# First modulation vectors by fp32 products on TensorE, with another order of the first loads

### What does this kernel compute?

```python
mod = (silu(c) @ wmod).reshape(8, 6, 1, -1)
sa, ca, ga, sb, cb, gb = (mod[:, i] for i in range(6))
ga, gb = clamp(ga), clamp(gb)        # |.| at least 0.25, sign kept
h = layernorm(x) * (1 + ca) + sa
x = x + ga * attn(h)     # silu(h@W_G) * groupnorm(retention(h@Wq, h@Wk, h@Wv)) @ W_O
h = layernorm(x) * (1 + cb) + sb
x = x + gb * ffn(h)      # act(h@W1 + b1) @ W2 + b2, widths 1024 -> 4096 -> 1024
```

### What was edited?

The constants go ahead of X on the SyncE queue, and `ones` is set by GpSimd instead of loaded. `sa` and `ca` are formed by fp32 products, one column of `silu_c` against 512 columns of the weight tile, two a tile, accumulated in PSUM; the row is copied to SBUF by VectorE and ScalarE, and eight products with one element of `ones` make columns of it. Slots of the first 16 tiles are released by TensorE. Wg comes in two column halves, the second after 14 of the 16 tiles; Wq waits for four centred tiles of Wv and Wk follows at once. VectorE does the layernorm of the first rows before the quantum arguments, and ScalarE's square root stands before its sine.

```diff
@@ constants, tiles
-    cst["ones"] = np.ones((128, 128), np.float32)
+NPE = 16
-    acc_ca = at("acc_ca", A + 8192, [128, 1024])
+    rows = at("rows", 194560, [1, 2048])
...
@@ SyncE
+                sync.dma_start(vecs[:, :], vec_h).then_inc(s_c, 16)
+                sync.dma_start(cols[:, :], cst_h["cols"]).then_inc(s_c, 16)
+                sync.dma_start(id_bf[:, :], cst_h["id_bf"]).then_inc(s_c, 16)
                 for c in range(4):
                     sync.dma_start(x0[c][:, :], X_h[c * 128:(c + 1) * 128, :]).then_inc(s_x0[c], 16)
                 for i, (kind, k) in enumerate(STREAM):
                     if prev_in_slot[i] is not None:
-                        sync.wait_ge(s_cons, prev_in_slot[i] + 1)
+                        if prev_in_slot[i] < NPE:
+                            sync.wait_ge(s_pcons, prev_in_slot[i] + 1)
+                        else:
+                            sync.wait_ge(s_cons, prev_in_slot[i] + 1 - NPE)
@@ GpSimd
-                attn_weight(wg, Wg_h, s_w["wg"])
-                gpsimd.wait_ge(s_cons, ITEM[("sa", 7)] + 1)
+                gpsimd.memset(ones[:, :], 1.0).then_inc(s_ones, 1)
+                for half in range(2):
+                    if half == 1:
+                        gpsimd.wait_ge(s_pcons, NPE - 2)
+                    for dk in range(8):
+                        gpsimd.dma_start(wg[:, dk, half * 512:(half + 1) * 512],
+                                         Wg_h[dk * 128:(dk + 1) * 128, half * 512:(half + 1) * 512]
+                                         ).then_inc(s_wg[half], 16)
+                gpsimd.wait_ge(s_cons, 4)
                 attn_weight(wq, Wq_h, s_w["wq"])
-                gpsimd.wait_ge(s_cons, ITEM[("ca", 7)] + 1)
                 attn_weight(wk, Wk_h, s_w["wk"])
@@ TensorE, vg
-                    if t == 0 and j == 0:
-                        tensor.wait_ge(s_w["wg"], 128)
+                    if t == 0 and j in (0, 4):
+                        tensor.wait_ge(s_wg[j // 4], 128)
@@ TensorE
+                def mod_first(v, k):
+
+                    i = 8 * v + k
+                    tensor.wait_ge(s_ld[slot_of[i]], 16 * (use_of[i] + 1))
+                    for half in range(2):
+                        mm = tensor.matmul(psum[4 + 2 * v + half][0:1, :], silu_c[:, k:k + 1],
+                                           slots[slot_of[i]][:, half * 512:(half + 1) * 512],
+                                           start=(k == 0), stop=(k == 7))
+                    mm.then_inc(s_pcons, 1)
+
+                def mod_first_columns(v):
+                    tensor.wait_ge(s_rowd, v + 1)
+                    tensor.wait_ge(s_rowa, v + 1)
+                    for dk in range(8):
+                        mm = tensor.matmul(psum[3 + v][:, dk:dk + 1],
+                                           rows[0:1, v * 1024 + dk * 128:v * 1024 + (dk + 1) * 128],
+                                           ones[0:1, 0:1], start=True, stop=True)
+                    mm.then_inc(s_sum, 1)
+
-                tensor.wait_ge(s_c, 64)
+                tensor.wait_ge(s_silu, 1)
+                tensor.wait_ge(s_ones, 1)
+                for k in range(8):
+                    mod_first(0, k)
+                tensor.wait_ge(s_c, 48)
                 for dk in range(3):
                     transposes_h(0, dk)
-                tensor.wait_ge(s_cons, ITEM[("sa", 7)] + 1)
-                mod_columns(psum[6], acc).then_inc(s_sum, 1)
-                tensor.wait_ge(s_cons, ITEM[("ca", 7)] + 1)
-                mod_columns(psum[7], acc_ca).then_inc(s_sum, 1)
+                for k in range(8):
+                    mod_first(1, k)
+                    if k == 1:
+                        mod_first_columns(0)
+                mod_first_columns(1)
                 for dk in range(3, 8):
                     transposes_h(0, dk)
@@ ScalarE
-                scalar.dma_start(vecs[:, :], vec_h).then_inc(s_c, 16)
...
-                scalar.wait_ge(s_c, 64)
+                scalar.wait_ge(s_c, 48)
                 scalar.activation(silu_c[:, :], vecs[:, 0:8], AF.Silu).then_inc(s_silu, 1)
+                ln_std(0)
                 scalar.wait_ge(s_qarg, 1)
                 scalar.activation(quant[:, 4, 0:64], quant[:, 2, 0:64], AF.Sin).then_inc(s_qsin, 1)
-                ln_std(0)
-                scalar.activation(dummy[:, 0:1], cols[:, 0:1], AF.Silu)
+                for v in range(2):
+                    scalar.wait_ge(s_pcons, 8 * v + 8)
+                    scalar.activation(rows[0:1, v * 1024 + 512:v * 1024 + 1024], psum[5 + 2 * v][0:1, :],
+                                      AF.Copy).then_inc(s_rowa, 1)
                 scalar.wait_ge(s_mod, 2)
@@ VectorE
-                vector.wait_ge(s_c, 64)
+                vector.wait_ge(s_c, 48)
+                ln_stats(first_x)
+                ln_normalise(0, lambda c: x0[c], s_x0n)
                 quantum_args()
-                ln_stats(first_x)
                 quantum_amplitude()
-                ln_normalise(0, lambda c: x0[c], s_x0n)
-                vector.wait_ge(s_silu, 1)
-                for k in range(8):
-                    mod_add("sa", k)
-                for k in range(8):
-                    mod_add("ca", k)
-                vector.wait_ge(s_sum, 1)
-                vector.tensor_copy(sa_c[:, :], psum[6][:, 0:8]).then_inc(s_mod, 1)
-                vector.wait_ge(s_sum, 2)
-                vector.tensor_scalar(ca_c[:, :], psum[7][:, 0:8], 1.0, None, ALU.add).then_inc(s_mod, 1)
+                for v in range(2):
+                    vector.wait_ge(s_pcons, 8 * v + 8)
+                    vector.tensor_copy(rows[0:1, v * 1024:v * 1024 + 512], psum[4 + 2 * v][0:1, :]
+                                       ).then_inc(s_rowd, 1)
+                    vector.wait_ge(s_sum, v + 1)
+                    vector.tensor_scalar((sa_c, ca_c)[v][:, :], psum[3 + v][:, 0:8], float(v), None, ALU.add
+                                         ).then_inc(s_mod, 1)
                 for k in range(8):
                     wv_centre(k)
```

More of the change, by code:

```diff
@@ L216, in build_program @@
     vmean = at("vmean", C + 2496, [128, 2, 8])
-    dummy = at("dummy", C + 2560, [128, 2])
     b1_c = vecs[:, 8:40]
@@ L242, in build_program @@
         s_cons = sem("s_stream_item_used")
+        s_pcons = sem("s_first_items_used")
+        s_ones = sem("s_ones_set")
+        s_rowd = sem("s_mod_rows_copied_dve")
+        s_rowa = sem("s_mod_rows_copied_act")
+        s_rowm = sem("s_mod_rows_mm")
         s_v = sem("s_dve_chain")
@@ L252, in build_program @@
         s_mod = sem("s_mod_cols_ready")
-        s_w = {nm: sem(f"s_{nm}_loaded") for nm in ["wg", "wq", "wk"]}
+        s_w = {nm: sem(f"s_{nm}_loaded") for nm in ["wq", "wk"]}
+        s_wg = [sem(f"s_wg_half{i}_loaded") for i in range(2)]
         s_w1 = [sem(f"s_w1q{q}_loaded") for q in range(4)]
@@ L386, in _ @@
                 w1_quarter(3)
-                gpsimd.wait_ge(s_cons, N4)
+                gpsimd.wait_ge(s_cons, N4 - NPE)
                 w2_quarter(1)
@@ L421, in transposes_h @@
                             last = ("x", 4 * tt + 3) if tt < 4 else ("x2", 4 * (tt - 4) + 3)
-                            tensor.wait_ge(s_cons, ITEM[last] + 1)
+                            tensor.wait_ge(s_cons, ITEM[last] + 1 - NPE)
                     for c in range(4):
@@ L434, in mod_rows @@
                 def mod_rows(name):
-                    tensor.wait_ge(s_cons, ITEM[(name, 7)] + 1)
+                    tensor.wait_ge(s_cons, ITEM[(name, 7)] + 1 - NPE)
                     for half in range(2):
@@ L448, in vg @@
                     p = take(("vg", t, j))
-                    if t == 0 and j == 0:
-                        tensor.wait_ge(s_w["wg"], 128)
+                    if t == 0 and j in (0, 4):
+                        tensor.wait_ge(s_wg[j // 4], 128)
                     if t == 0 and j == 8:
-                        tensor.wait_ge(s_cons, ITEM[("wv", 7)] + 1)
+                        tensor.wait_ge(s_cons, ITEM[("wv", 7)] + 1 - NPE)
                     wt = wv if w == "v" else wg
@@ L535, in out_proj @@
                         if t == 0:
-                            tensor.wait_ge(s_cons, ITEM[("wo", 7)] + 1)
+                            tensor.wait_ge(s_cons, ITEM[("wo", 7)] + 1 - NPE)
                     for h in range(8):
@@ L728, in tail_behind @@
                         m_cast(8 * t + 7)
-                scalar.dma_start(vecs[:, :], vec_h).then_inc(s_c, 16)
-                scalar.dma_start(cols[:, :], cst_h["cols"]).then_inc(s_c, 16)
-                scalar.dma_start(id_bf[:, :], cst_h["id_bf"]).then_inc(s_c, 16)
-                scalar.dma_start(ones[:, :], cst_h["ones"]).then_inc(s_c, 16)
-                scalar.wait_ge(s_c, 64)
+                scalar.wait_ge(s_c, 48)
                 scalar.activation(silu_c[:, :], vecs[:, 0:8], AF.Silu).then_inc(s_silu, 1)
+                ln_std(0)
                 scalar.wait_ge(s_qarg, 1)
```

(15 more changed lines are left out.)

### Where does the old version spend its time?

How to read it: one execution, slowest core, us unless ns; L and a number is a source line. 1 busy time by engine, 2 the same in 40 slices (tenths; PEclk the granted TensorE clock), 3 DMA queues, 4 the chain that set the end, 5 groups by cost and what they waited for, 6 DMA issues and landing times.

```text
span 978.6 us, 13992 instructions; the slowest of 8 cores (959.9 to 978.6 us)
## 1 busy us (share of the span) xinstructions
PE 813.2 (83%) x4408; PEld 397.0 (41%) x4408; DVE 528.4 (54%) x984; ACT 311.1 (32%) x722; POOL 119.0 (12%) x220
## 2 busy tenths in 40 slices
PE   0118877998879989978838959999999999999993
PEld 0113434454434544444313424444444444444441
DVE  2748498548853883456616712378326762377331
ACT  0103355544643664446401400243003420133000
POOL 1120000001101111213403301100110001100010
PEclk9999999999999999989978979999999999999997
DMA  8799652356543524943995942202121012100111
GB/s 209 198 251 247 196 185 91 90 160 189 145 132 101 136 94 91 192 127 73 160 172 168 191 99 72 80 1 87 47 83 44 12 33 85 65 22 1 44 65 43
DMA packets 37815, 109.61 MB, mean 112 GB/s; under 512 B 5360, under 2 KB 5616, under 8 KB 37744
## 3 DMA queue, kind: packets, MB, share of 16 engines
q0 software_dynamic: 22912, 56.64, 26.5%
q1 hardware_dynamic: 14256, 51.91, 17.4%
q10 hardware_dynamic: 576, 0.17, 0.1%
HBM read 114.99 MB, written 16.78 MB: 135 GB/s over the span
## 4 chain that ended last, share of the span: by engine, by line
PE 61%; DMA 15%; DVE 12%; issue 6%; ACT 4%; POOL 1%; DVEq 0%; ACTq 0%; POOLq 0%; SPq 0%
PE pb L627 22%; PE pb L608 19%; PE pb L468 6%; PE pb L457 5%; DMA xres<-L_attn_X 5%; PE pb L538 3%; DMA w2q<-L_ffn_W 3%; DMA slot<-L_wmod 3%; DMA slot<-L_attn_X 2%; ACT junk L671 2%; DVE gated L954 2%; DMA ones_sb<-ones 2%; DVE chain L937 1%; DVE acc L874 1%; PE pb L424 1%
## 5 line engine op out<-in xcount | busy, mean ns | idle before, releaser
L608 PE MATMUL pb<-hT,w1q 128*128 128x512 bf16 x1024 | 227.0, 383 | 24.5 <-DVE xres L966 20.6
L627 PE MATMUL pb<-w2q,act 128*128 128x512 bf16 x1024 | 227.9, 382 | 10.7 <-DMA w2q<-L_ffn_W 10.7
L608 PEld LDWEIGHTS pb<-hT,w1q 128*128 128x128 bf16 x1024 | 100.5, 99 | 147.0 <-issue 29.9
L627 PEld LDWEIGHTS pb<-w2q,act 128*128 128x128 bf16 x1024 | 99.9, 98 | 128.4 <-issue 14.0
L780 ACT ACTIVATE u<-pb,be_c 128x512 bf16<-128x512 f32 x128 | 87.7, 687 | 178.1 <-PE pb L608 171.9
L1093 DVE SCALAR_TENSOR_TENSOR t<-u,ap_c,pb 128x512 f32<-128x512 bf16 x128 | 95.5, 746 | 42.8 <-ACT u L780 41.0
L1108 DVE TENSOR_TENSOR t<-pb,gb 128x512 f32<-128x512 f32 x32 | 22.1, 692 | 163.5 <-PE pb L627 163.5
L644 ACT ACTIVATE hT<-pb,sb_c,cb_c 128x512 bf16<-128x512 f32 x32 | 24.5, 774 | 146.0 <-PE pb L424 145.8
L1097 DVE TENSOR_SCALAR act<-t,vecs_sb 128x512 bf16<-128x512 f32 x128 | 62.4, 487 | 14.1 <-DVE t L1093 0.5
L468 PE MATMUL pb<-hT,wk 128*128 128x512 bf16 x256 | 61.9, 386 | 6.8 <-DVE xres L966 6.2
L468 PE MATMUL pb<-hT,wq 128*128 128x512 bf16 x256 | 61.5, 384 | 4.6 <-DVE qring L909 1.5
(11 more groups left out here) (118 smaller groups left out, 853.1 us busy)
## 6 DMA issues: line engine op xcount, KB each, us to landing
slot<-L_wmod SPq DMA_DIRECT2D x48, 512.0 KB, 6.6
xres<-L_attn_X POOLq DMA_DIRECT2D x32, 256.0 KB, 4.6
x_scratch<-xres POOLq DMA_DIRECT2D x32, 256.0 KB, 3.0
slot<-x_scratch SPq DMA_DIRECT2D x16, 512.0 KB, 6.8
w1q<-L_ffn_W POOLq DMA_DIRECT2D x32, 256.0 KB, 16.4
w2q<-L_ffn_W POOLq DMA_DIRECT2D x32, 256.0 KB, 26.5
xres<-x_scratch POOLq DMA_DIRECT2D x32, 256.0 KB, 3.1
OUT<-xres POOLq DMA_DIRECT2D x32, 256.0 KB, 2.3
```

The costliest lines, as they stand in the source:

```text
L608: mm = tensor.matmul(p[:, :], w1[q][:, dk, f * 128:(f + 1) * 128], hT0[:, dk, :], start=(dk == 0), stop=(dk == 7))
L627: mm = tensor.matmul(p[:, :], act[:, fk, c * 128:(c + 1) * 128], w2[fk // 8][:, fk % 8, half * 512:(half + 1) * 512], start=(fk == 0), sto ...
```

### What were the times without the change?

| what | value |
|---|---|
| time, median of 3 runs | 978.98 us (977.69 to 979.08) |
| profiled execution, its own time | 980.15 us |
| span of its slowest core | 978.6 us |
| PE busy | 813.2 us, 83% |
| DVE busy | 528.4 us, 54% |
| ACT busy | 311.1 us, 32% |
| chain that ended last | PE 61%, DMA 15%, DVE 12%, issue 6% |

### What was expected?

The prediction took the DMA engines to bound the time until attention. The second head at about 110 instead of 116.61 us, plus about a microsecond for ga, gave a 7 to 8 us gain: 971.5 us, range 962 to 985.

### Did it help?

Run time stayed within half a per cent, up by 0.42%.

The changed kernel took 982.58 us (median of 20 runs) against 978.88 us: ratio 1.0042, interval 1.0023 to 1.0061. It is slower by about 4 us. In the profiled execution its slowest core has a span of 981.0 us (978.6 before), PE is busy for 847.4 us (813.2 before, the fp32 products among it) and DVE for 511.3 us (528.4).

A forecast was written before the change was run, and what follows sets the result against it.

The forecast's parts named there:

- What bounds the start: Until attention: DMA engines, not TensorE, are the bound; nearly 31 MB arrive by about 109 us, some 295 GB/s.
- the forecast's sum: Loads before attention: Wq issued near 66 us; about 13 MB still to come need 43 us, so Wk lands near 108.
- The fp32 products: Front, sa and ca sums: 1.7 us a tile at the high clock; 16 tiles end near 48 us, hT copies start near 54.
- The way to lose that the forecast named: Front: low-clock products, 54 us for 16 tiles, Wk past 120 us, kernel about 987 us; slower by over 0.2%: 0.23.
- The landing of Wk and what follows: Start of attention: Wk lands near 108 us; second head follows the first k product at about 110 instead of 116.61.
- about a microsecond for ga tiles already in their slots: Third modulation vector's tiles: about a microsecond added to the gain, making it 7 to 8 us.
- The rest of the kernel "shifts along": After the second head's start: the rest is TensorE work that moves earlier with it, keeping the gain of 7 to 8 us.

The follow-up runs named there:

- the filler: 46 one-element copies added to VectorE's program ahead of the first row copies, against the kernel with the fp32 products and the old load order; time fell by 0.7 us.

### Why was the prediction wrong?

The forecast was a gain of 7 to 8 us; the kernel lost about 4.

**The main cause.** Wk became the last weight to land, and tiles of `ga`, the third modulation vector, that the faster front had let loose took DMA time from it. In the changed kernel the first three `ga` tiles (0.5 MB each) landed at 107.5, 111.3 and 115.0 us, in between the last Wk tiles at 107.2, 110.4 and 115.2 us. With the `ga` loads held back until Wk was in, Wk landed at 108.4 us instead of 115.2, the third q copy (VectorE's copy of the third head's q product out of PSUM) came 6.2 us earlier, and the time went from 982.6 us (ratio 1.0042) to 977.0 us (0.9988); the two intervals do not touch. The Trainium skill, page "DMA: Bandwidth & Descriptors", section "Issuing engines are not separate DMA queues", states that transfers issued by different engines run on the same DMA engines and interleave; this trace agrees, with the landings above from SyncE's and GpSimd's queues.

So the whole gain of the front was gone by the third q copy: it came at 128.2 us, where two executions of the kernel before had it at 127.0 and 125.9. Behind it, the stretch to the seventeenth q copy took 179.1 to 179.9 us (means of the cores) in the five kernels with the fp32 products and 176.1 to 177.5 us in three executions without them: 1.6 to 3.8 us more that the forecast did not have.

**What bounds the start: right.** The forecast said that the DMA engines bound the time until attention. Their share was about 1 from 57 to 115 us after the change. Leaving out the hold on Wq and Wk (the wait for four centred tiles of Wv) brought their issue 14 us forward and Wk only 5.4 us, while the X tiles came 3.3 us later, and the time (980.9 us, ratio 1.0038) is not clear of the whole change's: an order of loads can move a wait, and the pile stays the same. In that kernel no `ga` tile landed ahead of the last of Wk (110.9 us against 109.8), which fits its early Wk; that its time did not fall as far as with `ga` held back is not explained. The rate in the forecast's sum is a little high: nearly 31 MB in 109 us are 284 GB/s and not 295, by which its 13 MB need 46 us and not 43. From Wq's issue to the end of Wk it was in fact 40.5 us with `ga` held back, from 67.9 us on, where the forecast had 43 us from 66 us on: two small errors that cancel.

**The fp32 products: right.** 1.7 us a tile was forecast, 1.8 us measured (eight records, two tiles, in 3.59 us). The way to lose that the forecast named, all products at the low clock with 54 us for the 16 tiles, did not happen: on the traced core the first tile alone took 3.57 us, the first five took 11.65 us with waits, the granted clock was 1.00 from 32 to 45 us, and all 16 were done by 54 us. The hT copies started at 57.4 us, where 54 was said.

**The landing of Wk and what follows: the step that failed.** The forecast let Wk land near 108 us and counted "about a microsecond for ga tiles already in their slots" as a gain. Without `ga` the landing was right: 108.4 us is what the kernel with `ga` held back shows. But the `ga` tiles were a cost and had to be put into that sum: 1.5 to 2 MB more ahead of the last Wk tile, 6.8 us by the comparison. The step had the sign of the term wrong because it asked when slots come free, and not what their next loads collide with.

**The rest of the kernel "shifts along": the second step that failed.** With `ga` held back Wk landed as forecast, yet the kernel gained 0.1% against before, which its interval doesn't tell from nothing, and not the 7 to 8 us of the forecast. Most of what is missing can be placed:

- The start of the second head's q product (median of the cores) moved from 116.5 us to 112.1 and not to 110. The first k product, for which the forecast left about 2 us, came behind a wait of 10 us and ran at the low clock: 3.57 us, and 1.89 us at the high one.
- The microsecond for `ga` was no gain.
- The stretch from the third to the seventeenth q copy took 179.8 us with `ga` held back, 2.3 to 3.7 us more than in the two executions of before. Kernels with the products lose 0.86 us of this in the heads of the first two row tiles to pauses of VectorE that 46 filler instructions moved away again, and 0.28 us to one pause of ScalarE; 1.0 to 2.5 us go at the boundary of the second and third row tile. A lower granted clock (0.95 to 0.96 against 0.97 to 0.98 over 255 to 310 us) goes with the products in five kernels of five; its cause is open.

The products and the order also cost apart. The load order alone, with the sums on VectorE, took 985.5 us; the products alone, with the old order, 981.4 us where the DMA argument gave no loss. Their 0.46% (0.21 to 0.71) is only partly accounted for: with the filler it was 0.17% (-0.10 to 0.44), and these intervals overlap.

### What carries over to other kernels?

Where the DMA engines are full, moving a load forward moves another one back: list all bytes that land before each wait ends, with those that the speed-up itself sets free, before any gain is booked. A prefetch whose slot comes free early should wait until the load that is needed sooner has landed; one wait did it here. A front that is 15 us faster is worth nothing where the next stage waits for the last of the same bytes.

### What did the runs show of the hardware that was not expected?

VectorE's program pauses for about 0.35 us at points about 256 records of the trace apart (records 443, 702, 955 and 1211 in the kernel before, on all eight cores; 315 and 571 in the changed one), and 46 instructions put in ahead of them moved the pauses back to where they stood before. Between the third and the seventeenth q copy two of them fall in either kernel; whether one costs anything depends on whether it falls into a stretch that VectorE bounds. The Trainium skill, page "Runtime: NRT & Kernel Launch", section "Instruction fetch mechanics", has instruction memory refilled in blocks of 256 instructions at a cost mostly hidden; the spacing here, 253 to 259 records, agrees with that size but for a few records, and in these heads the 0.35 us were not hidden. That the pauses are refills is an inference from the spacing; no run looked at the refills themselves.

A second execution of an unchanged kernel had a mean span of the cores 6.3 us shorter than the first, with the same stages up to the first heads to within about a microsecond. Single profiles show where a wait is; a difference of some microseconds in the whole span needs the repeated times.
